# Pairwise field products on one core: 48 of 195 units get the batch on partitions and are summed by ScalarE

### What does this kernel compute?

```python
# B = 512 samples, F = 40 fields, D = 64, 780 pairs (i < j)
e = jnp.stack([tbl_f[ids[:, f]] for f in range(40)], axis=1)      # (512, 40, 64)
viW = jnp.einsum('bpd,pde->bpe', e[:, i_idx, :], W)               # W: (780, 64, 64)
z = jnp.einsum('bpe,bpe->bp', viW, e[:, j_idx, :])                # (512, 780)
h = jnp.concatenate([z, dense_ctx], axis=1)                       # (512, 796)
h = jnp.maximum(h @ W_top1 + b_top1, 0.0)                         # 512 wide
h = jnp.maximum(h @ W_top2 + b_top2, 0.0)                         # 256 wide
y = h @ W_top3                                                    # (512, 1)
```

### Which lines change?

Field pairs 1, 3, 5 and 7 stay in SBUF as gathered, with the batch on partitions (`kept`). From pair 8 on the cross units of these four with k are replaced by "rows" units, four for each k, one for each 128 samples: 48 in place of 48. In a rows unit the stationary operand is a 64x128 piece of `x` and the moving one a 64x512 row of weights; the two matmuls write 128 samples by 2x512 into `y_ps`. VectorE multiplies that by `kept`. ScalarE then sums each run of 64 values with a copy that has an accumulator output, 16 copies for each unit, into columns of `z_rows`; two jobs ("z_turn") transpose these into two banks of `z_sb`. The rounds of selector sums fall from 49 to 37; the number of units (195) and of banks (7) stays. The rows units are placed one behind every 2.2 other units, from pair 8 on. Buffers and distances are changed too: fewer weight slots, jobs set further ahead.

```diff
+KEPT = (1, 3, 5, 7)
+ROWS_FROM = 8
+ROW_PROD_SLOTS = 4
+ROW_W_SLOTS = 2
+ROW_SUMS = 4 * len(KEPT)
+ROW_EVERY = 2.2
-W_SLOTS = 6
+W_SLOTS = 4
-ROW_SLOTS = 6
+ROW_SLOTS = 4
+ROW_LAG = 2
-LEAD = 3
+LEAD = 5
-PARTIAL_EVERY = 6
+PARTIAL_EVERY = 4
...
 def plan_units():
+    units = []
     for k in range(1, NP):
-        first[k] = len(units)
-        cross = [("cross", m, k) for m in range(k)]
+        own = [("cross", m, k) for m in range(k) if k < ROWS_FROM or m not in KEPT]
         if k % 4 == 3:
-            cross.insert(min(k, 6), ("inner", k // 4))
-        units += cross
-    return units, first
+            own.insert(min(k, 6), ("inner", k // 4))
+        units += own
+
+    start = units.index(("cross", 0, ROWS_FROM))
+    behind = [[] for _ in units]
+    for i in range(BT * (NP - ROWS_FROM)):
+        k, bt = ROWS_FROM + i // BT, i % BT
+        behind[max(start + int(ROW_EVERY * i), units.index(("cross", 0, k)) + 2 * bt)].append(("rows", k, bt))
+    units = [u for unit, more in zip(units, behind) for u in [unit] + more]
+    return units, {k: units.index(("cross", 0, k)) for k in range(1, NP)}
...
-        jobs_at[max(FIRST[4 * q + 3], s - 4)].append(("mix", q))
+        jobs_at[max(FIRST[4 * q + 3], s - 6)].append(("mix", q))
...
+    jobs_at[ROWED[BT * GROUPS_IN_BANK - 1] + 8].append(("z_turn", 0))
+    jobs_at[STEPS - 2].append(("z_turn", 1))
...
+            def sum_rows(s):
+                _, k, bt = UNITS[s]
+                act.wait_ge(prod_ready, s + 1)
+                for h in range(2):
+                    for n in range(2 * len(KEPT)):
+                        own = row_prod[:, NUMBER[s] % ROW_PROD_SLOTS, h, D * n:D * n + D]
+                        column = row_sum(k, h, n)
+                        ins = act.activation(own, own, ACT.Copy, accum_out=z_rows[:, bt, column:column + 1])
+                ins.then_inc(rows_summed, 1)
...
+                if s >= ROW_LAG and UNITS[s - ROW_LAG][0] == "rows":
+                    sum_rows(s - ROW_LAG)
...
             def multiply(s):
-                if s >= G_UNITS:
-                    dve.wait_ge(round_summed, (s - G_UNITS) // ROUND + 1)
-                unit = UNITS[s]
+                unit, n = UNITS[s], NUMBER[s]
+                if unit[0] == "rows":
+                    if n >= ROW_PROD_SLOTS:
+                        dve.wait_ge(rows_summed, n - ROW_PROD_SLOTS + 1)
+                    if n == 0:
+                        for place in range(len(KEPT)):
+                            dve.wait_ge(gathered[place], 16 * 2 * BT)
+                    leaf = kept[:, unit[2]:unit[2] + 1, :, :].rearrange("p o n d -> p o (n d)").to_broadcast([P, 2, B])
+                    dve.wait_ge(y_ready, s + 1)
+                    dve.tensor_tensor(row_prod[:, n % ROW_PROD_SLOTS], y_ps[:, s % Y_SLOTS], leaf,
+                                      ALU.mult).then_inc(prod_ready, 1)
+                    return
+                if n >= G_UNITS:
+                    dve.wait_ge(round_summed, (n - G_UNITS) // ROUND + 1)
...
+                elif job[0] == "z_turn":
+                    own = slice(P, P + REST_ROWS) if job[1] else slice(0, P)
+                    pe.wait_ge(rows_summed, BT * (ROW_GROUPS if job[1] else GROUPS_IN_BANK))
+                    for bt in range(BT):
+                        ins = pe.transpose(dst[0:own.stop - own.start, P * bt:P * bt + P], z_rows[:, bt, own], ident[:])
                     ins.then_inc(turned, 1)
...
+                if unit[0] == "rows":
+                    _, k, bt = unit
+                    for h, own in enumerate((low, high)):
+                        ins = pe.matmul(y_ps[:, slot, h, :], x[own, k, P * bt:P * bt + P],
+                                        w_rows_sb[own, (k - ROWS_FROM) % ROW_W_SLOTS, :], start=True, stop=True)
+                    ins.then_inc(y_ready, 1)
+                    return
```

More of the change, by code:

```diff
@@ L49 @@
 PARTIAL_PAIRS = 2
-PARTIAL_EVERY = 6
+PARTIAL_EVERY = 4
 SPACER = 128
-PACED_FROM = 9
+PACED_FROM = 12
 def plan_order():
@@ L64, in plan_units @@
 def plan_units():
-    units, first = [], {}
+    units = []
     for k in range(1, NP):
-        first[k] = len(units)
-        cross = [("cross", m, k) for m in range(k)]
+        own = [("cross", m, k) for m in range(k) if k < ROWS_FROM or m not in KEPT]
         if k % 4 == 3:
-            cross.insert(min(k, 6), ("inner", k // 4))
-        units += cross
-    return units, first
+            own.insert(min(k, 6), ("inner", k // 4))
[7 more added lines that the diff above has]
+    return units, {k: units.index(("cross", 0, k)) for k in range(1, NP)}
 UNITS, FIRST = plan_units()
 STEPS = len(UNITS)
[L79 to L85, removed]
+SUMMED = [s for s, u in enumerate(UNITS) if u[0] != "rows"]
+ROWED = [s for s, u in enumerate(UNITS) if u[0] == "rows"]
+NUMBER = {s: n for units in (SUMMED, ROWED) for n, s in enumerate(units)}
+CHUNKS = -(-len(SUMMED) // CHUNK)
+ROUNDS = -(-len(SUMMED) // ROUND)
+EARLY_BANKS = 2 * PARTIAL_PAIRS
+ROW_BANKS = (EARLY_BANKS, EARLY_BANKS + 1)
+BANKS = EARLY_BANKS + 3
+ROW_GROUPS = NP - ROWS_FROM
+GROUPS_IN_BANK = P // ROW_SUMS
+REST_ROWS = ROW_SUMS * (ROW_GROUPS - GROUPS_IN_BANK)
+DENSE_ROW = REST_ROWS
+assert STEPS == 195 and EARLY_BANKS * BANK_ROUNDS < ROUNDS <= (EARLY_BANKS + 1) * BANK_ROUNDS
+assert len(ROWED) == BT * ROW_GROUPS and REST_ROWS + N_DENSE <= P
 INNER_AT = {u[1]: s for s, u in enumerate(UNITS) if u[0] == "inner"}
@@ L102, in w_columns, with bank_of_round, row_pairs, row_sum @@
     return slice(D * at, D * at + D)
+def bank_of_round(r):
+    return r // BANK_ROUNDS if r < EARLY_BANKS * BANK_ROUNDS else BANKS - 1
 def z_row(s, bank, half):
-    r = s // ROUND
-    return r // BANK_ROUNDS, 32 * (s % ROUND) + 4 * (r % BANK_ROUNDS) + 2 * bank + half
+    r, u = divmod(NUMBER[s], ROUND)
+    return bank_of_round(r), 32 * u + 4 * (r % BANK_ROUNDS) + 2 * bank + half
+def row_pairs(k):
+    return [(h, 2 * n + hh, 2 * k + h, 2 * m + hh) for h in range(2) for n, m in enumerate(KEPT) for hh in range(2)]
+def row_sum(k, h, n):
+    return ROW_SUMS * (k - ROWS_FROM) + 2 * len(KEPT) * h + n
 def plan_jobs():
@@ L117, in plan_jobs @@
     for q, s in INNER_AT.items():
-        jobs_at[max(FIRST[4 * q + 3], s - 4)].append(("mix", q))
+        jobs_at[max(FIRST[4 * q + 3], s - 6)].append(("mix", q))
     for pair in range(PARTIAL_PAIRS):
-        start = ROUND * BANK_ROUNDS * 2 * (pair + 1) + SUM_LAG + 4
+        start = SUMMED[ROUND * BANK_ROUNDS * 2 * (pair + 1) - 1] + SUM_LAG + 3
         for m in range(M1):
             jobs_at[start + PARTIAL_EVERY * m].append(("partial", pair, m))
+    jobs_at[ROWED[BT * GROUPS_IN_BANK - 1] + 8].append(("z_turn", 0))
+    jobs_at[STEPS - 2].append(("z_turn", 1))
     return jobs_at
@@ L127 @@
 JOBS = [job for at in JOBS_AT for job in at]
-TURNS = [job for job in JOBS if job[0] in ("look", "turn", "partial")]
+TURNS = [job for job in JOBS if job[0] != "mix"]
 TURN_SEQ = {job: n for n, job in enumerate(TURNS)}
@@ L134, with plan_row_groups, last_of_round, dlrm_tower @@
 LOOKS = [job[1] for job in TURNS if job[0] == "look"]
+def plan_row_groups():
+    at = []
+    for j in range(ROW_GROUPS):
+        free = ROWED[BT * (j - ROW_W_SLOTS + 1) - 1] if j >= ROW_W_SLOTS else FIRST[EARLY_PAIRS - 1]
+        at.append(max(c for c in range(CHUNKS) if c < W_SLOTS or SUMMED[CHUNK * (c - W_SLOTS + 1) - 1] <= free))
+    return at
+ROW_GROUP_AT = plan_row_groups()
 assert LOOKS == list(ONE_HOT_PAIRS)
 def round_at(s):
-    r, rest = divmod(s - SUM_LAG - (ROUND - 1), ROUND)
-    return r if rest == 0 and r >= 0 else None
-def dlrm_tower(nc, ids, ids_one_hot, row_numbers, small_tables, tables, dense_t, w_units, w1, b1, w2, b2, w3, out):
+    last = s - SUM_LAG
+    if last >= 0 and UNITS[last][0] != "rows" and NUMBER[last] % ROUND == ROUND - 1:
+        return NUMBER[last] // ROUND
+    return None
+def last_of_round(r):
+    return SUMMED[min(ROUND * r + ROUND, len(SUMMED)) - 1]
+def dlrm_tower(nc, ids, ids_one_hot, row_numbers, small_tables, tables, dense_t, w_units, w_rows, w1, b1, w2, b2, w3, out):
     ctx = ExitStack()
@@ L158, in dlrm_tower @@
         rows = sb("rows", [P, ROW_SLOTS, BT, 2 * D])
+        kept = sb("kept", [P, BT, len(KEPT), 2 * D])
         x = sb("x", [P, NP, B])
         numbers = sb("numbers", [P, TK])
-        table = sb("table", [P, len(LOOKS), 2, TK, D])
         w_sb = sb("w_sb", [P, W_SLOTS, CHUNK * P])
@@ L169, in dlrm_tower @@
         spacer = sb("spacer", [P, SPACER])
-        with nc.sbuf_tensor("one_hot", [P, 2, TK, B], F32) as one_hot:
-            pass
+        with nc.sbuf_tensor("one_hot", [P, 2, TK, B], F32) as one_hot, \
+                nc.sbuf_tensor("table", [P, len(LOOKS), 2, TK, D], F32) as table:
+            pass
+        row_prod = sb("row_prod", [P, ROW_PROD_SLOTS, 2, B])
+        w_rows_sb = sb("w_rows_sb", [P, ROW_W_SLOTS, B])
+        z_rows = sb("z_rows", [P, BT, ROW_SUMS * ROW_GROUPS])
         w1_sb = sb("w1_sb", [P, BANKS, N1])
@@ L198, in dlrm_tower @@
```

(123 more changed lines are left out.)

### What does the profiler show before the change?

The page is one execution under the profiler, slowest core; times in us unless marked ns, Lnnn a source line. Parts: engine busy times, 40 slices in busy tenths (PEclk is TensorE's granted clock), DMA queues, the critical chain, the costliest instruction groups (busy, mean ns, idle before and its releaser), DMA issues.

```text
span 365.9 us, 4723 instructions
## 1 busy us (share of the span) xinstructions
PE 349.1 (95%) x1848; PEld 118.1 (32%) x1848; DVE 259.1 (71%) x271; ACT 38.4 (10%) x61; POOL 153.9 (42%) x261
## 2 busy tenths in 40 slices
PE   0989979999999999999999999999999999999997
PEld 0332223333323333333333333333333333333342
DVE  3956688378787787665768787887668687877430
ACT  1010300030100301010000300000000001200232
POOL 2888888337776754443534453253223000000000
PEclk9999989999999999999999999999999999999999
DMA  6961122002722222112202221122022000000000
GB/s 205 409 246 22 23 79 75 20 14 73 277 83 64 92 77 72 59 22 73 68 11 73 72 69 23 58 71 68 13 65 68 5 0 2 0 0 3 0 1 0
DMA packets 11448, 24.29 MB, mean 66 GB/s; under 512 B 3857, under 2 KB 3857, under 8 KB 11298
## 3 DMA queue, kind: packets, MB, share of 16 engines
q1 hardware_dynamic: 7330, 19.79, 15.4%
q0 software_dynamic: 4096, 4.20, 5.5%
HBM read 23.98 MB, written 0.00 MB: 66 GB/s over the span
## 4 chain that ended last, share of the span: by engine, by line
PE 87%; issue 8%; DVE 2%; DMA 1%; ACT 1%; SPq 0%; DVEq 0%
PE y_ps L477 45%; PE z_ps L500 24%; PE t_ps L456 4%; PE y_ps L508 3%; PE t_ps L447 2%; PE t_ps L429 2%; PE y_ps L429 2%; PE y_ps L538 2%; DVE one_hot L385 1%; DMA x<-in_ids_one_hot 1%; PE y_ps L483 1%; DVE prod L407 1%; ACT x L321 1%; PE t_ps L544 0%; ACT prod L363 0%
## 5 line engine op out<-in xcount | busy, mean ns | idle before, releaser
L407 DVE TENSOR_TENSOR prod<-y_ps,x 128x1024 f32<-128x1024 f32 x190 | 221.0, 1217 | 75.7 <-PE y_ps L477 74.4
L477 PE MATMUL y_ps<-x,w_sb 64*128 64x512 f32 x760 | 182.5, 610 | 4.9 <-ACT x L321 2.3
L308 POOL DMA_INDIRECT rows<-in_tbl,ids_sb x128 | 122.7, 958 | 129.6 <-PE y_ps L477 92.7
L477 PEld LDWEIGHTS y_ps<-x,w_sb 64*128 64x128 f32 x760 | 67.0, 186 | 109.3 <-issue 58.2
L500 PE MATMUL z_ps<-prod,selector 128*32 128x512 f32 x780 | 95.3, 604 | 0.0
L500 PEld LDWEIGHTS z_ps<-prod,selector 128*32 128x32 f32 x780 | 20.6, 110 | 67.9 <-issue 37.7
L429 PE MATMUL t_ps<-one_hot,table 128*64 128x512 f32 x96 | 22.8, 631 | 8.4 <-DVE one_hot L385 8.4
L385 DVE TENSOR_SCALAR one_hot<-x,numbers 128x512 f32<-128x512 int32 x64 | 27.2, 496 | 4.9 <-DMA x<-in_ids_one_hot 4.9
L303 POOL MEMSET spacer<- 128x128 f32 x127 | 30.5, 240 | 0.1
L321 ACT ACTIVATE x<-t_ps 128x512 f32<-128x512 f32 x18 | 10.8, 597 | 188.8 <-PE t_ps L447 149.9
L456 PE MATMUL t_ps<-z_sb,w_sb 128*128 128x512 f32 x32 | 15.9, 618 | 0.0
(11 more groups left out here) (30 smaller groups left out, 36.1 us busy)
## 6 DMA issues: line engine op xcount, KB each, us to landing
w_sb<-in_w_units SPq DMA_DIRECT2D x25, 512.0 KB
x<-in_ids_one_hot SPq DMA_DIRECT2D x8, 256.0 KB, 4.9
table<-in_small_tables SPq DMA_DIRECT2D x8, 256.0 KB, 4.8
rows<-in_tbl,ids_sb POOLq DMA_INDIRECT x128
w_sb<-in_w SPq DMA_DIRECT2D x1, 1792.0 KB
w_sb<-in_w SPq DMA_DIRECT2D x1, 512.0 KB
ids_sb<-in_ids SPq DMA_DIRECT2D x1, 80.0 KB, 4.7
z_sb<-in_dense_t SPq DMA_DIRECT2D x1, 32.0 KB
```

The source lines that it names most:

```text
L308: pool.indirect_dma_start(rows[:, n % ROW_SLOTS, bt, h * D:(h + 1) * D], None, tables[f], bass.IndirectOffsetOnAxis(ap=ids_sb[:, bt, f:f + ...
L407: dve.tensor_tensor(prod[:, at:at + 2, :], y_ps[:, s % Y_SLOTS], leaf, ALU.mult).then_inc(prod_ready, 1)
L477: ins = pe.matmul(y_ps[:, slot, h, :], w_sb[own, c % W_SLOTS, at:at + P], x[own, m, :], start=True, stop=True)
```

### How long did it take before?

| what | value |
| --- | --- |
| time, median of 3 (lowest to highest) | 365.91 us (365.79 to 366.19) |
| the profiled execution: its own time | 367.68 us |
| the profiled execution: span on the core | 365.9 us |
| TensorE (PE) busy, share of the span | 349.1 us, 95% |
| VectorE (DVE) busy | 259.1 us, 71% |
| ScalarE (ACT) busy | 38.4 us, 10% |
| GpSimd (POOL) busy | 153.9 us, 42% |
| mean granted TensorE clock | 0.995 of full |

### What was predicted before the run?

TensorE was taken as the bound: 12 rounds of 1.8 us leave it, about 22 us, and two z_turns add about 1 us, giving 345 us; with 4 us for queueing, 349 us was predicted, range 343 to 378 us.

### Faster or slower?

Faster: a run takes 3.3% less time than it did.

The changed kernel took 354.62 us (median of 4 runs, 351.51 to 355.21) against 366.05 us, a ratio of 0.9666 (95% interval 0.9618 to 0.9714). Timed again beside other runs it took 351.59 us (350.49 to 355.29) against 365.97 us, a ratio of 0.9625 (0.9557 to 0.9693). The spread follows the granted TensorE clock: runs at a mean clock of 1.00 had spans of 348.7 to 350.1 us, runs at 0.99 had 353.4 to 353.5 us. The kernel before, at a clock of 1.00, had spans of 363.6 to 364.7 us. At equal clock the change is worth about 14.5 us (364.0 - 349.5, the means of 14 and of 4 spans at 1.00).

A forecast was written before the change was run, and what follows sets the result against it.

The forecast's parts named there:

- The rounds were worth 22 us of TensorE's time: Selector sums on TensorE: 12 rounds of 1.8 us leave, about 22 us.
- A rows unit's products: Weight products on TensorE: should cost the same as those of the cross unit replaced, 0.84 us.
- The two transposes of the row sums: The two z_turns on TensorE: they add about 1 us.
- An accumulating copy at 0.22 to 0.25 us: ScalarE's copy of 64 columns: taken at 0.22 to 0.25 us, priced only by bounds below 628 ns.
- ScalarE full at 0.24 us a copy, the gain gone at 0.27 us: ScalarE between rows units: 3.8 us for 16 copies, 0.24 us each; each 0.01 us above adds 7.7 us.
- The sum: Time between two rows units: 3.7 us of units, about 4.2 us with turns and partial layers.
- Four microseconds for queueing behind VectorE: VectorE's 195 products at 1.16 us pitch have little slack between rows units; 4 us charged for queueing.
- The slower rival: ScalarE's copies at about 0.30 us pace the rows units, VectorE and TensorE wait: 391 us; chance of slower 0.35.

### Why was the prediction right, and which terms were off?

**The main cause.** The kernel became 11.4 us faster by the medians first measured (366.05 to 354.62 us), and 14.5 us faster at equal clock, because 12 of 49 rounds of selector sums, 1.85 us each, left TensorE, which holds the chain that ended last before and after. The sums by accumulating copies run on ScalarE beside it and put only one wait of 2.5 us on the path. Two runs bear this out from either side. With 12 rounds cut in the kernel before and nothing moved to ScalarE, the time fell by 16.4 us. With the change's new distances alone (turns, partial layers and mixes at other steps, fewer weight slots), it stayed within its uncertainty, a ratio of 0.9997 (0.9972 to 1.0021).

**The rounds were worth 22 us of TensorE's time: right.** The stretch from TensorE's first unit of pair 8 to the part of the first layer that comes behind the units ran at a clock of 1.00 in both profiles. By the spacing of TensorE's starts, the rounds in it fell from 77.9 to 55.6 us, 22.3 us less. A rows unit's products cost what a cross unit's cost, 0.95 and 0.96 us in the mean (0.86 us where nothing held them). The two transposes of the row sums, forecast at 1 us, took 1.1 us.

**An accumulating copy at 0.22 to 0.25 us: right, but it was a bet.** Every ScalarE copy of the profile before had 512 columns, so its rows could not price 64. The trace of the changed kernel has a copy of 242 ns and a read of the accumulator of 188 ns, which overlap to one copy every 0.239 us (3.82 us for 16). The Trainium skill, page "ScalarE: Activation LUTs", section "What ACT_TABLE_LOAD costs", states 186 ns and 0.833 ns for each element for an ACTIVATE with immediate operands, and 93 ns of overlap between neighbours. By that a copy of 64 columns is 239 ns, an estimate; the trace agrees, with 242 ns, and here also with the overlap: 242 + 188 - 2 x 93 = 244 ns, against 239 ns measured. ScalarE's copies of 64x512 show no such overlap (last section).

**ScalarE full at 0.24 us a copy, the gain gone at 0.27 us: too tight.** The sum allowed 4.2 us between rows units. It took 0.84 us for a unit's products, from their share of the chain; the spacing of starts from pair 8 on gives 0.93 us in the kernel before. From the first to the last rows unit ScalarE had 223.7 us, 4.7 us for each of 48, and was idle for 21.5 us of them. Full is therefore 0.239 + 21.5 / 768 = 0.27 us. With 20 copies for each unit in place of 16 the kernel took 380.78 us, which shows the cliff itself: 46 us more of copies cost 29.3 us of span, so some 17 us were absorbed, and ScalarE took 60% of the chain. The gain of 14.5 us at equal clock would be used up at about 0.239 + (17 + 14.5) / 768 = 0.28 us, an estimate from that one run, whose mean clock was 0.97.

**Four microseconds for queueing behind VectorE: right in size, though no row had priced it.** In the same stretch the products of 165 units took TensorE 153.85 us before and 157.80 us after, 4.0 us more (0.932 and 0.956 us for each). This comes whether ScalarE works or not: it was 157.7 us with half of the accumulating copies left out, and 158.1 us in the kernel before with 12 rounds cut. The trace points to VectorE. Back to back, it starts a unit every 1.13 us, where TensorE needs 0.86 us. No unit of the stretch took TensorE 1.13 us before; 8 did after, and 9 with the 12 rounds cut. A round of sums had let VectorE catch up; take the round away and part of its time returns as a wait for a PSUM slot. No run changed VectorE's own time, so this reading is argued from the spacing.

**The term that was missing: one wait behind ScalarE.** The forecast gave ScalarE's queue no cost as long as its copies fitted in. It cost 2.5 us at one place: a turn and a partial layer share a PSUM bank in one step, and the copy between them stood behind 16 accumulating copies. With that turn four steps earlier the wait is gone from the trace, and the stretch is 2.6 us shorter. With half of the accumulating copies the wait was 0.7 us. It was 0.7 us too in the kernel before with the new distances alone, so some 1.8 us of it are the accumulating copies and the rest is the shared step.

**The account.** In that stretch: -22.3 us of rounds, +1.1 us of the two transposes of the row sums, +4.0 us of slower products, +2.6 us from the shared step (the wait of 2.5 us, by starts): -14.6 us. The stretch itself went from 253.5 to 238.9 us, 14.6 us less, and the whole kernel was 14.5 us faster at equal clock.

**The rest of the distance to the forecast.** The forecast was 349 us; runs at a clock of 1.00 took 350.5 to 351.9 us, and the missing wait of 2.5 us covers that. The median of 354.62 us has the granted clock in it: three of those four runs had 0.99 or 0.995. No such execution of the changed kernel was profiled, so where it lost the clock is not shown.

**The slower rival** (copies of 0.30 us pace everything) did not happen; its mechanism is real, as the run with 20 copies for each unit shows.

### What carries over to other kernels?

Work that moves from the bounding engine to an idle one counts at its price on the bound, less what the engine next in line takes back: look for operations that were, without meaning to be, the time in which that engine caught up. Before filling an idle engine, price its smallest operation in the profile, and leave room for the small copies that others wait for: they queue behind the new work. If one of them hands over a buffer, put a few steps between the two users of that buffer.

### What did the runs show of the hardware?

- A ScalarE copy with an accumulator output appears as two instructions, 242 and 188 ns for 64 columns. Their rows add up to 328 us for 768 copies, but ScalarE was busy for 220.7 us in all: they overlap, and only the spacing of starts (0.239 us) gives the price.
- ScalarE's copies of 64x512 into `x_mix` show no such overlap: each starts 24 ns behind the end of the copy before it, so four took 2.59 us for a duration of 0.628 us each. An accumulating copy right behind the last of them starts 93 ns before that one ends. Both wait for a semaphore, and the copy in front of each increments one, so semaphores by themselves are not the reason. What is stays open.
